# Cross-attention layer on one core: the first chunk's outputs divided by way of transfers, the third chunk's rows turned and projected earlier

**Profiler page.** The page is one execution under the profiler, slowest core; times in us unless marked ns, Lnnn a source line. Parts: engine busy times, 40 slices in busy tenths (PEclk is TensorE's granted clock), DMA queues, the critical chain, the costliest instruction groups (busy, mean ns, idle before and its releaser), DMA issues.

```text
span 352.9 us, 5716 instructions
## 1 busy us (share of the span) xinstructions
PE 345.1 (98%) x2242; PEld 268.9 (76%) x2242; DVE 240.2 (68%) x422; ACT 177.6 (50%) x232; POOL 77.4 (22%) x63
## 2 busy tenths in 40 slices
PE   7979999999999999999999999999999999999997
PEld 7864356889578875889668876789668885799896
DVE  4995668779458885589548885779657872674451
ACT  6568675544564355635464455644555537431320
POOL 7469305200320008100230007300150030002000
PEclk9999999999999999999999999999999999999999
DMA  7860320551037211471126310570225500430101
GB/s 259 330 241 30 152 80 23 125 147 65 19 111 174 74 59 44 117 210 35 45 97 178 83 63 32 124 206 13 76 93 149 114 4 32 120 41 2 59 2 59
DMA packets 24842, 34.30 MB, mean 97 GB/s; under 512 B 5187, under 2 KB 13943, under 8 KB 24559
## 3 DMA queue, kind: packets, MB, share of 16 engines
q1 hardware_dynamic: 23776, 32.56, 31.3%
q10 hardware_dynamic: 1039, 1.37, 1.1%
HBM read 7.93 MB, written 4.19 MB: 34 GB/s over the span
## 4 chain that ended last, share of the span: by engine, by line
PE 94%; DVE 3%; POOL 1%; issue 0%; ACT 0%; POOLq 0%
PE ps L1261 26%; PE ps L1111 25%; PE ps L1125 9%; PE ps L960 7%; PE ps L1138 7%; PE ps L987 5%; PE ps L994 5%; PE ps L1078 5%; PE ps L1278 2%; DVE neg_max L712 1%; PE ps L1029 1%; PE ps L1096 1%; PE ps L1063 1%; POOL rstd L405 0%; DVE xn L694 0%
## 5 line engine op out<-in xcount | busy, mean ns | idle before, releaser
L560 ACT ACTIVATE probs<-ps 77x1024 f32<-77x1024 f32 x64 | 62.3, 1017 | 56.1 <-PE ps L1078 54.2
L1261 PE MATMUL ps<-w_hi,h_hi 128*128 128x256 f32 x240 | 71.0, 296 | 0.0
L620 ACT ACTIVATE h_full<-ps,par 128x512 f32<-128x512 f32 x64 | 43.5, 688 | 52.1 <-PE ps L1111 52.1
L1261 PE MATMUL ps<-w_lo,h_hi 128*128 128x256 f32 x240 | 67.6, 282 | 0.0
L1261 PE MATMUL ps<-w_hi,h_lo 128*128 128x256 f32 x240 | 67.6, 282 | 0.0
L1261 PEld LDWEIGHTS ps<-w_hi,h_hi 128*128 128x128 f32 x240 | 45.2, 188 | 17.7 <-issue 16.7
L712 DVE TENSOR_REDUCE neg_max<-ps 128x8 fp32r<-128x616 f32 x56 | 42.3, 794 | 7.8 <-PE ps L994 7.8
L1261 PEld LDWEIGHTS ps<-w_lo,h_hi 128*128 128x128 f32 x240 | 45.3, 189 | 0.0
L1261 PEld LDWEIGHTS ps<-w_hi,h_lo 128*128 128x128 f32 x240 | 45.2, 188 | 0.0
L1111 PE MATMUL ps<-x2t_hi,w_hi 128*128 128x512 f32 x128 | 40.8, 400 | 0.0
L1111 PE MATMUL ps<-x2t_lo,w_hi 128*128 128x512 f32 x128 | 40.1, 394 | 0.0
(11 more groups left out here) (114 smaller groups left out, 533.2 us busy)
## 6 DMA issues: line engine op xcount, KB each, us to landing
q_stack<-qt_hi SPq DMA_DIRECT2D x32, 256.0 KB, 2.4
x<-in_x SPq DMA_DIRECT2D x8, 512.0 KB, 3.4
q_stack<-qt_lo SPq DMA_DIRECT2D x16, 256.0 KB, 4.9
out<-x SPq DMA_DIRECT2D x7, 512.0 KB, 2.8
h_full<-o_raw SPq DMA_DIRECT2D x14, 128.0 KB, 2.6
h_full<-max_inv SPq DMA_DIRECT2D x7, 256.0 KB, 4.3
h_lo<-o_raw SPq DMA_DIRECT2D x12, 128.0 KB, 2.6
h_lo<-max_inv SPq DMA_DIRECT2D x6, 256.0 KB, 5.0
```

The costliest lines, as they stand in the source:

```text
L560: act.activation(probs[0:NK, g % PTR, :, :], PAIR[g % 2][0:NK], ACT.Exp, scale=SCALE).then_inc(S["exp_ready"], 1)
L620: act.activation(h_full[:, f, :], BANK[CD[f % 2]], ACT.Silu, bias=par[:, B1 + f:B1 + f + 1]).then_inc(S["h_full_ready"], 1)
L1261: last = pe.matmul(BANK[CD[s]][:, q * D:(q + 1) * D], h[a][:, f, (2 * s + q) * P:(2 * s + q + 1) * P], w2[w][:, f, :], start=(f == 0 and q ...
```

**Old kernel.**

- time, median of 3: 355.73 us
- the profiled execution: 354.72 us, span 352.9 us, granted TensorE clock 1.0
- busy: PE, PEld, DVE, ACT, POOL: 98%, 76%, 68%, 50%, 22%
- chain that ended last, by engine: PE 94%, DVE 3%, POOL 1%
- PE's waits from 14 to 80 us: for xn (DVE L694) 1.1; for neg_max (L712) 0.6 before scores and 0.5 before the turn of the maxima; for x (L799) 0.4; for max_inv (L718) 0.2
- last turn of the third chunk's maxima: starts 76.97 us; the first down tile follows at 77.37 us

**Task.**

```python
# x (4, 1024, 256), ctx (4, 77, 256), 16 heads of 16, all float32
q  = layernorm(x,   ln_q_g,  ln_q_b)  @ Wq.T
kv = layernorm(ctx, ln_kv_g, ln_kv_b) @ Wkv.T      # split into k and v, 77 rows each
attn = softmax(q @ k^T * 16**-0.5)                 # by head
x = x + (attn @ v) @ Wo.T + bo
x = x + silu(x @ W1.T + b1) @ W2.T + b2            # inner width 1024
```

**Modification.** The first chunk's outputs are gathered, inverted, spread and multiplied as those of all later ones, with `h_full` as the place for them once the raw weights there are no longer needed; the 24 turns of `turn_o` and behind it go, and so do `divide_o` and the copies on GpSimd that kept the late value projections' inputs. All four value projections stand between the first chunk's scores. `turn_x(THIRD)` and `project_q(THIRD)` stand between the second chunk's pairs, `project_o(FIRST)` and `turn_x2(FIRST)` between the third chunk's scores, and up tiles 2 to 7 follow one another. `keep_busy` (turns of the identity with an unused result) stands four times, 17 turns in all.

```diff
 def scaled(c, t):
+    return h_full[:, 2 * KT + t, :] if known(c, FIRST) else o_raw[:, 2 * t, :]
...
# SyncE, behind the stacking of the first chunk
-            for t in range(KT):
+            def stack_second(t):
                 sp.wait_ge(S["st_ps"], upto(FIRST, NP, QPT * (t + 1)))
                 for r, s in ((0, 0), (2, 0), (1, 1)):
                     stack_queries(sp, r, s, t)
-            sp.wait_ge(S["mt_ready"], upto(SECOND, 1, 1))
-            for g in range(SENT, NP):
-                send_max(SECOND, g)
+            stack_second(0)
...
+            sp.wait_ge(S["w1_lo_ready"], 1)
             sp.wait_ge(S["w2_lo_ready"], 1)
+            gather_outputs(sp, FIRST, 0)
+            gather_outputs(sp, FIRST, 1)
+            stack_second(1)
+            rows_of_inv(FIRST, 0)
+            sp.wait_ge(S["mt_ready"], upto(SECOND, 1, 1))
+            for g in range(SENT, 6):
+                send_max(SECOND, g)
+            spread_inv(FIRST, 0)
+            rows_of_inv(FIRST, 1)
+            for g in range(6, NP):
+                send_max(SECOND, g)
+            spread_inv(FIRST, 1)
# ScalarE
             for j in (2, 3):
                 act.wait_ge(S["pv_ps"], upto(FIRST, QT, j + 1))
                 act.activation(o_raw[:, j, :], BANK[AB[j % 2]], ACT.Copy).then_inc(S["o_raw_ready"], 1)
-            projected_v(3)
+                act.wait_ge(S["w1_lo_ready"], 1)
+                act.wait_ge(S["w2_lo_ready"], 1)
+                gather_outputs(act, FIRST, j)
             for g in range(NP):
                 exps(SECOND, g)
-                if g == 3:
-                    for k in range(KT):
-                        act.wait_ge(S["at_ps"], k + 1)
-                        act.activation(xt[0][:, k, :], CD_BANKS[k], ACT.Copy).then_inc(S["o_hi_ready"], 1)
+                if g == 4:
+                    turned_hi(THIRD, CD_BANKS)
+            queries_hi(THIRD, CD_BANKS)
+            scaled_hi(FIRST, 0)
+            scaled_hi(FIRST, 1)
             turned_x2(FIRST, CD_BANKS)
# VectorE
+            invert_sums(FIRST, 0)
             turned_max(SECOND, BANK["C"])
-            for q in range(QT):
-                divide_o(q)
+            stats_of(THIRD)
+            mean_var(THIRD)
+            invert_sums(FIRST, 1)
+            normalise(THIRD)
+            dve.wait_ge(o_loaded[0], upto(FIRST, 32, 32))
             save_o(SECOND, 0)
+            for k in range(KT):
+                turned_lo(THIRD, CD_BANKS, k)
+            save_o(SECOND, 1)
+            scale_o(FIRST, 0)
+            dve.wait_ge(o_loaded[1], upto(FIRST, 32, 32))
+            save_o(SECOND, 2)
+            queries_lo(THIRD, CD_BANKS, 0)
+            scale_o(FIRST, 1)
+            queries_lo(THIRD, CD_BANKS, 1)
+            save_o(SECOND, 3)
             o_lo(FIRST, 0)
             o_lo(FIRST, 1)
...
+            find_max(THIRD, 0)
+            invert_sums(SECOND, 0)
+            add_o(FIRST, CD_BANKS, (0,))
+            find_max(THIRD, 1)
+            add_o(FIRST, CD_BANKS, (1,))
+            find_max(THIRD, 2)
             x2_lo(FIRST, CD_BANKS)
...
             find_max(THIRD, 3)
             turned_max(THIRD, TURNED[0])
# TensorE, the first chunk's scores
             scores(FIRST, 0, True, (0,))
             pe.wait_ge(S["kd_lo_ready"], KT)
+            project_v(0, BANK["D"])
             turn_x(SECOND, CD_BANKS, 0)
             scores(FIRST, 0, True, (1,))
...
             scores(FIRST, 1, True, (0,))
-            project_v(0, BANK["A"])
+            project_v(1, BANK["A"])
             scores(FIRST, 1, True, (1,))
-            project_v(1, BANK["B"])
+            project_v(2, BANK["B"])
             scores(FIRST, 2, True, (0,))
+            project_v(3, BANK["A"])
             scores(FIRST, 2, True, (1,))
...
             first_pairs(FIRST)
-            project_v(2, BANK["B"])
+            pe.wait_ge(S["v_ready"], B)
+            keep_busy(BANK["A"], 4)
...
             scores_by_bank(SECOND, 3, 1)
-            pe.wait_ge(S["o_raw_ready"], upto(FIRST, QT, 3))
-            project_v(3, BANK["A"])
             turn_max(SECOND, BANK["C"])
             pe.wait_ge(S["exp_ready"], upto(FIRST, NP, NP))
             first_pairs(SECOND)
-            turn_o(0)
-            turn_o(1)
+            keep_busy(BANK["D"], 5)
             pair_scores(SECOND, 2)
-            turn_o(2)
-            turn_o(3)
+            keep_busy(BANK["D"], 5)
             pair_scores(SECOND, 3)
-            pe.wait_ge(S["o_nat_ready"], 2)
+            keep_busy(BANK["D"], 3)
             values(SECOND, 0)
-            pe.wait_ge(S["o_nat_ready"], QT)
-            for k in range(KT):
-                for q in range(QT):
-                    last = turn(CD_BANKS[k][:, q * P:(q + 1) * P], o_nat[:, q, k * P:(k + 1) * P])
-                last.then_inc(S["at_ps"], 1)
+            turn_x(THIRD, CD_BANKS, 0)
+            turn_x(THIRD, CD_BANKS, 1)
             pair_scores(SECOND, 4)
             pair_scores(SECOND, 5)
             values(SECOND, 1)
+            pair_scores(SECOND, 6)
+            pair_scores(SECOND, 7)
+            project_q(THIRD, CD_BANKS, (0,))
+            values(SECOND, 2)
+            project_q(THIRD, CD_BANKS, (1,))
+            values(SECOND, 3)
+            pe.wait_ge(S["exp_ready"], upto(SECOND, NP, NP))
+            scores(THIRD, 0, True)
             pe.wait_ge(S["wo_lo_ready"], 1)
             project_o(FIRST, CD_BANKS, (0,))
-            pair_scores(SECOND, 6)
+            scores(THIRD, 1, True)
             project_o(FIRST, CD_BANKS, (1,))
-            pair_scores(SECOND, 7)
+            scores(THIRD, 2, True)
             turn_x2(FIRST, CD_BANKS)
-            values(SECOND, 2)
-            values(SECOND, 3)
-            pe.wait_ge(S["exp_ready"], upto(SECOND, NP, NP))
+            scores(THIRD, 3, True)
             up_tile(FIRST, 0)
-            turn_x(THIRD, TURNED, 0)
-            turn_x(THIRD, TURNED, 1)
             up_tile(FIRST, 1)
-            up_tile(FIRST, 2)
-            project_q(THIRD, PROJ)
-            up_tile(FIRST, 3)
-            scores(THIRD, 0, True)
-            up_tile(FIRST, 4)
-            scores(THIRD, 1, True)
-            up_tile(FIRST, 5)
-            scores(THIRD, 2, True)
-            up_tile(FIRST, 6)
-            scores(THIRD, 3, True)
-            up_tile(FIRST, 7)
             turn_max(THIRD, TURNED[0])
+            for f in range(2, FT):
+                up_tile(FIRST, f)
```

More of the change, by code:

```diff
@@ L126, in build @@
         o_raw = sb("o_raw", [P, QT, C])
-        rsum = sb("rsum", [P, QT, H])
-        o_nat = xn
+        spare = sb("spare", [P, 1])
         sums = sb("sums", [HALF, KT, HALF])
@@ L144, in build @@
         last_o, last_inv = xn_flat[:, 0:C], xn_flat[:, C:2 * C]
+        FIRST = (0, 0)
         def with_bo(c):
@@ L150, in packed, with scaled @@
         def packed(c, t):
+            if known(c, FIRST):
+                return h_full[:, t, :]
             return last_o if t == 1 and known(c, LAST) else o_all[t]
         def repeated(c, t):
+            if known(c, FIRST):
+                return h_full[:, KT + t, :]
             return last_inv if t == 1 and known(c, LAST) else inv_all[t]
+        def scaled(c, t):
+            return h_full[:, 2 * KT + t, :] if known(c, FIRST) else o_raw[:, 2 * t, :]
         w1_raw = h_full[:, 0:4, :].rearrange("p f n -> p (f n)").rearrange("p (k n) -> p k n", k=KT)
@@ L193, in build @@
             s_ps max_ready mt_ps mt_ready st_ps exp_ready pv_ps o_raw_ready
-            ot_ps rsum_ready o_nat_ready at_ps o_hi_ready o_lo_ready op_ps x2_ready
+            o_hi_ready o_lo_ready op_ps x2_ready
             s_half_ps max_half_ready x2t_ps x2_hi_ready x2_lo_ready x2b_ready h_ps h_full_ready h_hi_ready h_lo_ready
@@ L223, in stack_queries, with gather_outputs @@
                           ).then_inc(q_stack_loaded[t], 16)
+        def gather_outputs(eng, c, j):
+            t, part = j // 2, j % 2
+            eng.wait_ge(S["o_raw_ready"], upto(c, QT, j + 1))
+            eng.dma_start(sums[32 * part:32 * part + 32, t, :], o_raw[1:P:32, j, :]).then_inc(sums_loaded[t], 16)
+            eng.dma_start(packed(c, t)[HALF * part:HALF * part + HALF, :], o_raw[0:P:2, j, :]
+                          ).then_inc(o_loaded[t], 16)
         def slot(g):
@@ L259, in _ @@
             sp.dma_start(w2_raw, w2T).then_inc(S["w2_loaded"], 16)
[L261 to L268, removed]
             def rows_of_inv(c, t):
-                sp.wait_ge(S["inv_ready"], beyond_first(c, KT, t + 1))
+                sp.wait_ge(S["inv_ready"], upto(c, KT, t + 1))
                 for half in range(2):
@@ L277, in spread_inv @@
             def spread_inv(c, t):
-                sp.wait_ge(inv_rows_loaded[t], beyond_first(c, 32, 32))
+                sp.wait_ge(inv_rows_loaded[t], upto(c, 32, 32))
                 sp.dma_start(repeated(c, t), inv_rows[H * t:H * t + H, :].unsqueeze(1).broadcast_to(
@@ L289, in part1 @@
                 if core is not None:
-                    gather_o(core, 0)
```

(127 more changed lines are left out.)

27 lines of the change are left out of this document (1 added, 26 removed).

**Predicted.** TensorE was taken to bound the changed stretch, from about 18 to 77 us. The terms -3.1 - 1.2 - 0.4 + 2.2 + 1.3 + 1.5 + 1.2 gave +1.5 us; forecast 357.2 us, range 354.6 to 359.0.

**Effect.** Run time went up by 3.6%.

The changed kernel takes 367.99 us (median of 4, 367.41 to 370.09), the kernel before 356.1 us beside it (355.44 to 356.63): a ratio of 1.0361, 95% interval 1.0338 to 1.0385. The forecast was 357.2 us in a range of 354.6 to 359.0. It had the direction and missed the size by some 11 us. Executions of these kernels differ by where, and for how long, TensorE's granted clock falls, so the granted clock is given beside a time where it matters.

What follows compares the result with a forecast made beforehand.

Steps and rivals of the forecast that it cites:

- 4 us of new waits: TensorE idle made by the new order: 1.3 us for an exponential, 1.5 before a projection, 0.3 and 0.9 at up tiles.
- The divided outputs come by transfer: First chunk's divided outputs arrive by transfer with some 3 us to spare, so nothing was added.
- Two value projections go into early waits: Projections of 1.02 and 0.86 us fill waits for the second chunk's xn and a maximum: 1.2 us gained.
- 4 of its 17 fillers: The 17 filler turns put on TensorE's path were priced at 2.2 us in all.
- 1.3 us idle for the sixth exponential: Third rows' cast delays the sixth exponential, which the eighth pair needs: TensorE idle about 1.3 us.
- 1.5 us ahead of the first chunk's output projection: Behind the last values, a save and two subtractions on VectorE against 0.6 us of scores: about 1.5 us idle.
- 0.3 and 0.9 us about the first up tile: VectorE is fuller with maxima, additions and x2 subtractions; the first up tile waits: 0.3 and 0.9 us.
- The up tiles that now follow one another pay for nothing: Contiguous up tiles pay for none of the new waits, since the following stage already runs without waits.
- moves the whole tail: Every microsecond added or taken from about 18 to 77 us shifts the tail, itself left alone by the change.
- The strongest way to the other side: Fillers fall wholly into exponential waits (-2.2 us), the sixth's wait nearly closes: 354.4 us; chance of faster 0.22.
- the prediction's sum: All gains and costs on TensorE's path in the changed stretch together: +1.5 us.

**Why the prediction was wrong.**

**The main cause.** The kernel before waits 0.6 us in all on TensorE between 40 and 80 us. The changed one waits 0.8, 2.0 and 1.3 us there and some shorter times, and its granted clock was 0.50 from 45.6 to 62.7 us and from 69.5 to 72.9 us. The first fall stood between the waits of 0.8 and 2.0 us. With useless turns of the identity put into the three longest waits, the kernel went from 368.0 to 364.1 us, and to 362.5 us in the one execution of four whose clock stayed at 1.00. So of the 12 us lost some 5.5 are the clock; the rest is the new order and its waits, which cost 5.2 to 5.7 us even at full clock and with the rows of maxima in time. 0.50 and 1.00 are the two levels, 1.2 and 2.4 GHz. The Trainium skill, page "TensorE: Matmul & The Clock Gate", section "What's actually happening", says that a gate ahead of the array sets its clock by how busy it has been of late, and that a half rate and the full rate are the two states seen. The trace agrees: no stretch that lies between two changes shows another value, and with the waits filled the clock fell less or not at all. The prediction had no term for the clock; it listed 4 us of new waits and priced each at its own length.

**The divided outputs come by transfer "with some 3 us to spare, so I add nothing for them".** This is the step that failed first. The outputs did come in time; what came late was something else that uses the same transfers. The row of maxima for the second chunk's third pair of heads landed 3.42 us after its issue, and TensorE waited 2.0 us for it. SyncE's queue had held it back for 0.7 us before that. With all six rows ahead of the inverse rows the queue held it back no longer, and it still took 3.07 us; with the first chunk's gathers also cut to an eighth of their columns it landed in 2.23 us. The DMA engines' share from 44 to 46 us was 0.74 in the first of these two kernels and 0.09 in the second (one trace of each). Moving the row ahead of the inverse rows but behind the gathers gained 0.2 us of the wait. So at the third pair it is mostly the traffic. The Trainium skill, page "DMA: Bandwidth & Descriptors", section "Issuing engines are not separate DMA queues", says that transfers started by different engines run on the same 16 DMA engines and interleave. By that rule gathers that ScalarE starts still meet SyncE's rows, and the trace agrees: the DMA engines' share was 1.05 from 44 to 46 us, against 0.01 in the kernel before. At the seventh pair it is the queue's order: in the kernel with small gathers but only four rows ahead of the inverse rows, the seventh pair's row went out only at 52.4 us, behind a round trip of inverse sums, and TensorE waited 2.4 us. With all six rows ahead and small gathers neither wait was over 0.5 us, and the kernel took 360.5 us at full clock, 2 us less than the kernel with fillers in its three longest waits.

**Two value projections go into early waits and gain 1.2 us.** Mis-sized. They did go into the early waits, but the last maxima, which the late projection had hidden, then ended a wait of 0.8 us. With this part and its 4 fillers alone put into the kernel before, it took 355.8 us against 355.3 (ratio 1.0024, 0.9991 to 1.0057): no gain. Its trace is 0.2 us ahead of the kernel before at the second chunk's output projection. The prediction's 1.2 us, less the 0.5 us at which it priced 4 of its 17 fillers, would be 0.7. In three of ten executions the clock fell for a time, and they took 3 us more.

**1.3 us idle for the sixth exponential, 1.5 us ahead of the first chunk's output projection, 0.3 and 0.9 us about the first up tile.** These held. The traces show 1.4 (with the clock kept up by fillers), 1.34, 0.30 and 0.71 us. What was missing is that from the third chunk's queries to the first up tile VectorE carries the whole chain: with the rows of maxima in time it did so for 9.8 us on end, and work, fillers and two waits of 0.8 and 0.7 us on TensorE stood beside it.

**The up tiles that now follow one another pay for nothing, "since the following stage already runs without waits".** It had no waits before; it got one. The second chunk's last sums are now inverted behind the third chunk's turned maxima, and their spread landed at 91.1 us, 9.5 us after that, so that the second chunk's output projection waited 0.7 us. Inverting them earlier took 0.8 us out of the trace and 0.5 us off the median, the latter not beyond the spread.

**Every microsecond "moves the whole tail, which the change leaves alone".** The change does not leave it alone: in every later phase SyncE now sends the inverse rows of the first half of the heads earlier, ahead of the last gathers, and VectorE inverts their sums before it adds the down tiles' results. From the start of the second chunk's output projection to the end the kernel before took 272.6 us and the one with the value projections alone moved 272.7 us; the changed kernel took 273.4, and all eight traced variants of it 273.3 to 273.9. So the changed kernel loses 0.7 us in the tail. That the moved inverse rows are the reason was not tried and stays open.

**The strongest way to the other side: the fillers fall into waits, 354.4 us.** It did not come: at full clock, with the rows of maxima in time, the new order still costs 5.2 to 5.7 us, where the prediction's sum was 1.5 us. Up to the second chunk's output projection the profiled execution with the rows in time loses 4.5 us, and 1.0 us more in the tail. Of the 4.5 us, 0.8 are the late inverse sums, 0.5 a wait for the row that remained and 0.5 the gain that the value projections did not bring (0.2 us instead of 0.7). With the predicted 1.5 these make 3.3, and 1.2 us is not assigned.

**What to carry to other kernels.**

A wait on a busy TensorE costs more than its length when its granted clock falls: look at the clock of the stretch first, and when an order leaves gaps of about a microsecond, close together, price them at the half clock as well. Replacing compute by transfers is free only if the small, urgent transfers of the same stretch still go out and land in time: list what else the queue and the DMA engines carry there, not only whether the moved data arrives.

**What the runs showed of the hardware.**

A fall of the clock outlasted its wait by far. In the changed kernel it came 2.4 us behind a wait of 0.8 us and 1 us ahead of one of 2.0 us, and the clock stayed at 0.50 for 17 us although TensorE was busy for 9.93 of 10 us in the middle of it; behind the wait of 1.34 us it stayed there for 3.4 us. With the wait of 0.8 us filled the fall came inside the next one, of 2.4 us, and lasted 10 us. In single traces a wait of 1.4 us and one of 0.6 us had a fall behind them. The kernel before with only the value projections moved, whose longest wait past 40 us is 0.8 us, showed a fall in three of ten executions. The same kernel without and with a fall was 3.4 us apart there (354.8 against 358.2 us), and 6.4 us with all six rows ahead and whole gathers (360.7 against 367.1 us). The first row of maxima, a transfer of 4 KB, took 3.07 us to land beside whole gathers and 2.23 us beside small ones, with the same order of transfers; over all traces shown here a row took from 1.59 to 3.42 us. The DMA engines' share alone does not say which: the row of 1.59 us went at a share of 0.58, and in the kernel with fillers in three waits the first row, issued 0.7 us later beside whole gathers, took 2.46 us.
